# One VectorE product for a group of both layers, tower by tiles, layer 1 in two parts (DLRM tower with a compressed interaction network)

### Which function is being tuned?

```python
# x0 = e: (1024 samples b, 32 fields m, 16 dims d), gathered by ids
xk = x0
for W in (W0, W1, W2):                 # W: (32, hk_before, 64)
    xk = relu(einsum('bmd,bhd,mhk->bkd', x0, xk, W))
    outs.append(sum(xk, axis=2))       # over d
z = concatenate(outs, axis=1)          # (1024, 192)
h = concatenate([z, dense_ctx], axis=1)          # (1024, 208)
h = maximum(h @ W_top1 + b_top1, 0.0)            # (1024, 512)
h = maximum(h @ W_top2 + b_top2, 0.0)            # (1024, 256)
y = h @ W_top3
```

### Which lines change?

For a step in which layers 2 and 3 both have a pair, VectorE writes the two products of a group with one instruction of 4096 columns (`products_of_both`) in place of two of 2048. The two layers share one `xk` tensor and one pair of semaphores `z_ready` and `z_used`; so that the two slots of `xb` are read with a positive stride, the layers swap sides of `xk` and `z` in some steps (`side_of`). Layer 1 on TensorE comes in two parts, ahead of groups 1 and 2 (tiles 0 and 1; tiles 2, 3 and the squares), except in the steps that turn rows, where it comes in three as before. The tower works on tiles of 128 samples, not on parts of 256: a layer 1 unit has two blocks m, a layer 2 unit has one block m with all four k, and one unit comes ahead of group 3 in each step from step 10 on. GpSimd issues eight gathers a step from the fourth pair on, where it issued nine in four of the steps.

```diff
+    for tile in range(TILES - 1):
+        first = PPT * tile + 10
+        units = [(1, tile, (0, 1)), (1, tile, (2, 3)), (2, tile, (0,)), (2, tile, (1,))]
+        if tile < TILES - 2:
+            places = [(first + i, 3) for i in range(4)]
         else:
-            for i in range(2 * M2):
-                plan[first + M1, i] = (2, c, i // 2, 2 * (i % 2), 2)
-    plan[PAIRS + 3, 1] = (1, 3, None, 0, 2)
-    plan[PAIRS + 4, 1] = (2, 3, None, 0, M1)
+            places = [(PAIRS + 2, 1), (PAIRS + 2, 3), (PAIRS + 3, 2), (PAIRS + 4, 1)]
+        plan.update(zip(places, units))
...
-GATHERS = {DVE_PAIRS: TPC + 4} | {t: TPC + 1 for t in range(2 * PPT - 1, 3 * PPT - 1)}
+GATHERS = {DVE_PAIRS: TPC + 4}
...
-        h1 = sb("h1", [P128, M1, PART])
+        h1 = sb("h1", [P128, M1, P128])
...
-        xk = [pb(f"xk{n}", [P128, 2, COLS]) for n in (2, 3)]
+        xk_both = pb("xk", [P128, 2, 2, COLS])
+        xk = [xk_both[:, u, :, :] for u in range(2)]
...
-        z_ready = [sem("z2_ready"), sem("z3_ready")]
-        z_used = [sem("z2_used"), sem("z3_used")]
+        z_ready = sem("z_ready")
+        z_used = sem("z_used")
...
+        def made(p, g=0):
+
+            return GROUPS * (p - 3) + g
+
+        def side_of(n, p):
+
+            if in_range(p - 3) and in_range(p - 5):
+                later = (p - 3) % SLOTS > (p - 5) % SLOTS
+                return 1 - n if later else n
+            return n
+
+        def l1_parts(p):
+
+            if p <= PPT or p == PPT + 2:
+                return {2: range(L1_TILES)}
+            if p < 3 * PPT or p % PPT:
+                return {1: range(2), 2: range(2, L1_TILES)}
+            return {g: range(2 * g, min(2 * g + 2, L1_TILES)) for g in range(GROUPS - 1)}
...
-                wait(act, z_ready[n], GROUPS * (t - 1) + GROUPS // 2 * (u + 1))
+                p = t + 3 + 2 * n
+                wait(act, z_ready, made(p - 1, GROUPS // 2 * (u + 1)))
+                into = xk[u][:, side_of(n, p), :]
...
+            def products_of_both(p, g):
+
+                u, v0 = g // 2, GROUP * (g % 2)
+                (s2, loads), (s3, _) = load_of(p - 3), load_of(p - 5)
+                if u == 0:
+                    (wait_top if v0 else wait_low)(dve, p - 3)
+                if g % 2 == 0:
+                    for n in range(2):
+                        dve.wait_ge(xk_ready[n], 2 * (p - 3 - 2 * n) + u + 1)
+                src = xb[:, min(s2, s3), v0:v0 + GROUP, :]
+                src = bass.AP(src.tensor, src.offset,
+                              [list(src.ap[0]), [abs(s2 - s3) * MT * COLS, 2], [COLS, GROUP], [1, COLS]])
+
+                wait(dve, z_used, made(p, g) - 1)
+                nc.vector.tensor_tensor(z[:, :, g % 2, :, :], src,
+                                        xk[u].unsqueeze(2).broadcast_to([P128, 2, GROUP, COLS]),
+                                        ALU.mult).then_inc(z_ready, 1)
...
             def step(tile, j):
+                p = PPT * tile + j
                 for g in range(GROUPS):
-                    for n, lag in ((0, 3), (1, 5)):
-                        t = PPT * tile + j - lag
-                        if in_range(t):
-                            products(n, t, g)
+                    if in_range(p - 3) and in_range(p - 5):
+                        products_of_both(p, g)
+                    elif in_range(p - 3):
+                        products_alone(0, p, g)
+                    elif in_range(p - 5):
+                        products_alone(1, p, g)
...
+                for i, m in enumerate(ms):
+                    for k in range(2 if layer == 1 else M1):
+                        if layer == 1:
+                            rows_k = P128 if k == 0 else HID + DIM
+                            weight, data = wt1_sb[0:rows_k, k, bass.ts(m, P128)], zsum[k][0:rows_k, cols]
                         else:
...
+                            weight, data = wt2_sb[:, k, bass.ts(m, P128)], h1[:, k, :]
+                        last = nc.tensor.matmul(turned[:, bass.ts(i, P128)], weight, data, start=k == 0,
+                                                stop=k == (2 if layer == 1 else M1) - 1)
+                last.then_inc(part_done, 1)
...
             def both_layers(p, bank, g):
 
-                pe.wait_ge(z_ready[0], GROUPS * (p - 3) + g + 1)
-                pe.wait_ge(z_ready[1], GROUPS * (p - 5) + g + 1)
+                pe.wait_ge(z_ready, made(p, g) + 1)
                 for v in range(GROUP):
                     k = GROUP * g + v
                     for n in range(2):
                         last = nc.tensor.matmul(acc[bank][HID * n:HID * (n + 1), :], weights[n][:, k, :],
-                                                z[:, n, g % 2, v, :], start=k == 0, stop=k == 2 * MT - 1)
-                        if v == GROUP - 1:
-                            last.then_inc(z_used[n], 1)
+                                                z[:, side_of(n, p), g % 2, v, :], start=k == 0, stop=k == 2 * MT - 1)
+                last.then_inc(z_used, 1)
...
-                    if p < 2 * PPT:
-
-                        if g == 2:
-                            layer1(p - 2, j % 2)
-                    elif g < GROUPS - 1 and in_range(p - 2):
-                        layer1(p - 2, j % 2, range(2 * g, min(2 * g + 2, L1_TILES)))
+                    if g in l1_parts(p) and in_range(p - 2):
+                        layer1(p - 2, j % 2, l1_parts(p)[g])
```

More of the change, by code:

```diff
@@ L70 @@
 WARM_START, WARM_PICKED, WARM_LAYER2, WARM_BOTH = 16, 20, 20, 10
-PART = 2 * P128
-PARTS = [(0, PART), (PART, PART), (2 * PART, PART), (3 * PART, P128)]
 def tower_schedule():
     plan = {}
[L79 to L83, removed]
-            for i in range(2 * M2):
-                plan[first + M1 + i, 3] = (2, c, i // 2, 2 * (i % 2), 2)
-        else:
-            for i in range(2 * M2):
-                plan[first + M1, i] = (2, c, i // 2, 2 * (i % 2), 2)
-    plan[PAIRS + 3, 1] = (1, 3, None, 0, 2)
-    plan[PAIRS + 4, 1] = (2, 3, None, 0, M1)
+    for tile in range(TILES - 1):
[3 more added lines that the diff above has]
+            places = [(first + i, 3) for i in range(4)]
+        else:
+            places = [(PAIRS + 2, 1), (PAIRS + 2, 3), (PAIRS + 3, 2), (PAIRS + 4, 1)]
+        plan.update(zip(places, units))
     return plan
 TOWER = tower_schedule()
-GATHERS = {DVE_PAIRS: TPC + 4} | {t: TPC + 1 for t in range(2 * PPT - 1, 3 * PPT - 1)}
+GATHERS = {DVE_PAIRS: TPC + 4}
 def field_order(sizes):
@@ L206, in build_program @@
         h2_last = [xk[1][:, 1, 0:P128], acc1[:, 0:P128]]
-        y_early = [acc[1][0:1, 0:2 * PART], acc[1][QUAD:QUAD + 1, 0:PART + P128]]
+        y_early = [acc[1][0:1, :], acc[1][QUAD:QUAD + 1, 0:BATCH - P128 - COLS]]
         y_last = acc[0][0:1, 0:P128]
@@ L269, in parts_ended @@
         def parts_ended(p, g):
-            return sum(1 for at, (layer, c, m, k0, ks) in TOWER.items()
-                       if at < (p, g) and (layer == 1 or k0 + ks == M1))
+            return sum(1 for at in TOWER if at < (p, g))
+        def made(p, g=0):
[11 more added lines that the diff above has]
+            return {g: range(2 * g, min(2 * g + 2, L1_TILES)) for g in range(GROUPS - 1)}
         def steps(step, first=0):
@@ L355, in load_xb @@
                 if t >= SLOTS:
-                    sp.wait_ge(z_ready[1], GROUPS * (t - SLOTS) + product)
+                    sp.wait_ge(z_ready, made(t - SLOTS + 5, product))
                 src = wheel[t // PPT % 2, t % PPT, SHIFT[v0]:, :]
@@ L553, in spread @@
                 act.wait_ge(r_ready[n], t + 1)
-                wait(act, z_ready[n], GROUPS * (t - 1) + GROUPS // 2 * (u + 1))
+                p = t + 3 + 2 * n
+                wait(act, z_ready, made(p - 1, GROUPS // 2 * (u + 1)))
+                into = xk[u][:, side_of(n, p), :]
                 if u == 0:
                     for q in (0, 2):
-                        last = nc.scalar.activation(xk[n][QUAD * q:QUAD * (q + 2), 0, :], r[n][:, jj, :], ACT.Copy)
+                        last = nc.scalar.activation(into[QUAD * q:QUAD * (q + 2), :], r[n][:, jj, :], ACT.Copy)
                 else:
@@ L560, in spread @@
                         k0 = QUAD * ((q + 1) % 2)
-                        last = nc.scalar.activation(xk[n][QUAD * q:QUAD * (q + 1), 1, :], r[n][k0:k0 + QUAD, jj, :],
+                        last = nc.scalar.activation(into[QUAD * q:QUAD * (q + 1), :], r[n][k0:k0 + QUAD, jj, :],
                                                     ACT.Copy)
@@ L565, in tower_out @@
             def tower_out(p, g):
[L567 to L570, removed]
+                layer, tile, ms = TOWER[p, g]
                 act.wait_ge(part_done, parts_ended(p, g) + 1)
-                if layer == 1 and c == 0 and m == 0:
+                if layer == 1 and tile == 0:
                     act.wait_ge(tower_loaded, 16 * 7)
[L574 to L581, removed]
+                for i, m in enumerate(ms):
```

(101 more changed lines are left out.)

### What did one profiled run look like?

One profiled execution on the slowest core, in us unless ns is written; L12 is line 12 of the kernel. 1 busy time (PEld: TensorE's weight loads), 2 busy tenths in 40 slices (PEclk: granted clock), 3 DMA queues, 4 the chain that ended last, 5 costly groups with the idle time before them and its releaser, 6 DMA issues.

```text
span 631.0 us, 8822 instructions
## 1 busy us (share of the span) xinstructions
PE 597.0 (95%) x3210; PEld 255.0 (40%) x3210; DVE 590.6 (94%) x293; ACT 335.0 (53%) x599; POOL 438.3 (69%) x351
## 2 busy tenths in 40 slices
PE   7888988899999899999999999999999999998988
PEld 6755333333333334333333333333333333333355
DVE  5689999899999999999999999999999999999874
ACT  0345544566545456665555556666555555666242
POOL 7777888888888878888888888887883355320020
DMA  8587593248433644348433744347432724300000
GB/s 297 133 288 249 149 323 123 102 105 288 148 107 93 223 140 156 136 107 279 138 113 91 237 139 155 136 116 271 152 113 73 253 111 151 133 1 1 1 2 1
DMA packets 49054, 92.01 MB, mean 146 GB/s; under 512 B 12865, under 2 KB 35857, under 8 KB 40818
## 3 DMA queue, kind: packets, MB, share of 16 engines
q1 hardware_dynamic: 39554, 88.61, 41.4%
q0 software_dynamic: 7584, 1.96, 2.7%
q10 hardware_dynamic: 1872, 0.88, 0.6%
HBM read 81.70 MB, written 9.70 MB: 145 GB/s over the span
## 4 chain that ended last, share of the span: by engine, by line
PE 63%; POOL 16%; DMA 5%; issue 5%; DVE 5%; SPq 3%; ACT 1%; ACTq 0%; POOLq 0%; DVEq 0%
PE acc_l L860 47%; PE acc_l L845 8%; POOL rows L441 8%; POOL z L496 6%; DVE z L732 3%; PE turned L818 2%; DMA wheel<-lines 2%; PE turned L822 2%; POOL zacc L456 2%; SPq L322 2%; DMA x<-wheel 2%; PE acc_l L871 1%; DMA xb<-pack 1%; DVE rows L706 1%; SPq L366 1%
## 5 line engine op out<-in xcount | busy, mean ns | idle before, releaser
L732 DVE TENSOR_TENSOR z<-xb,xk 128x2048 f32<-128x2048 f32 x256 | 565.0, 2279 | 21.5 <-PE acc_l L860 12.4
L860 PE MATMUL acc_l<-z,w_sb 128*64 128x512 f32 x1920 | 435.6, 595 | 9.5 <-DVE z L732 8.3
L441 POOL DMA_INDIRECT rows<-tbl,ids_sb x224 | 216.1, 965 | 68.5 <-issue 66.8
L860 PEld LDWEIGHTS acc_l<-z,w_sb 128*64 128x64 f32 x1920 | 140.5, 137 | 244.6 <-issue 240.4
L496 POOL TENSOR_TENSOR z<-x,xb 128x2048 f32<-128x2048 f32 x29 | 132.5, 4569 | 43.2 <-DMA xb<-wheel 42.8
L561 ACT ACTIVATE xk<-r 32x512 f32<-32x512 f32 x256 | 151.6, 592 | 18.7 <-DVE z L732 14.9
L543 ACT ACTIVATE r<-acc_l 64x256 f32<-64x256 f32 x72 | 27.2, 377 | 184.0 <-PE acc_l L845 177.9
L845 PE MATMUL acc_l<-z,w_sb 128*64 128x256 f32 (+1 forms) x640 | 86.5, 384 | 9.2 <-POOL z L496 5.2
L557 ACT ACTIVATE xk<-r 64x512 f32<-64x512 f32 x128 | 76.2, 596 | 6.0 <-DVE z L732 3.5
L845 PEld LDWEIGHTS acc_l<-z,w_sb 128*64 128x64 f32 (+1 forms) x640 | 44.5, 135 | 74.8 <-issue 61.5
L456 POOL TENSOR_TENSOR zacc<-zacc,r 128x512 f32<-128x512 f32 (+1 forms) x31 | 39.6, 1279 | 42.2 <-ACT r L547 33.8
(11 more groups left out here) (67 smaller groups left out, 140.4 us busy)
## 6 DMA issues: line engine op xcount, KB each, us to landing
xb<-wheel SPq DMA_DIRECT2D x63, 1024.0 KB, 5.0
x<-wheel SPq DMA_DIRECT2D x124, 64.0 KB
rows<-tbl,ids_sb POOLq DMA_INDIRECT x237
wheel<-lines SPq DMA_DIRECT2D x12, 160.0 KB
wheel<-lines SPq DMA_DIRECT2D x7, 256.0 KB
wheel<-lines SPq DMA_DIRECT2D x7, 192.0 KB
wheel<-lines SPq DMA_DIRECT2D x6, 224.0 KB
xb<-pack SPq DMA_DIRECT2D x1, 1152.0 KB, 10.1
```

Of the source, the lines that this page charges most:

```text
L441: pool.indirect_dma_start(out=rows[:, tile % 2, n, :], out_offset=None, in_=tables[n], in_offset=bass.IndirectOffsetOnAxis(ap=ids_sb[:, n: ...
L732: nc.vector.tensor_tensor(z[:, n, g % 2, :, :], xb[:, s, v0:v0 + GROUP, :], xk[n][:, u, :].unsqueeze(1).broadcast_to([P128, GROUP, COLS]), ...
L860: last = nc.tensor.matmul(acc[bank][HID * n:HID * (n + 1), :], weights[n][:, k, :], z[:, n, g % 2, v, :], start=k == 0, stop=k == 2 * MT - 1)
```

### What were the times without the change?

| | value |
|---|---|
| median of 3 runs | 634.67 us (633.84 to 635.31) |
| the profiled execution's own time | 632.85 us |
| its span in the profile | 631.0 us |
| TensorE (PE) busy | 597.0 us, 95% |
| VectorE (DVE) busy | 590.6 us, 94% |
| GpSimd (POOL) busy | 438.3 us, 69% |
| ScalarE (ACT) busy | 335.0 us, 53% |
| granted TensorE clock, mean | 1.00 |

### Faster or slower?

Slower: a run takes 0.59% more time than it did.

The changed kernel takes 637.5 us (median of 13 runs, 635.04 to 639.33), the one before 633.84 us beside it (13 runs, 631.54 to 636.08). The ratio is 1.0059, with a 95% interval of 1.0044 to 1.0074: slower by about 0.6%. The profiled execution took 638.48 us, with a span of 636.7 us.

What follows compares the result with a forecast made beforehand. VectorE and TensorE together were taken to bound the kernel. Joining's 8.5 us gain, less 5 us for layer 1's lumps, plus 1.5 us from spread tower units, made about 5 us: 629.8 us, range 625.5 to 635.0 us.

Steps and rivals of the forecast that it cites:

- VectorE's and TensorE's needs are nearly the same where the change acts: From about 100 to 580 us, a step's eight VectorE products take 17.64 us, TensorE's work about 17.1 us, 17.35 with quarter turn.
- Joining saves 70 to 80 ns a group: In 120 groups with both layers, VectorE saves 8.5 to 9.5 us in all; TensorE can follow by at most 7 us.
- The two parts of layer 1 hold VectorE up: Before a group that a tower unit follows, layer 1's second lump delays VectorE 0.1 to 0.2 us a step, 3 to 5 us.
- Spreading the four tower units near the end: In one step near the end, where VectorE stood 2.04 us, spreading out four tower units gains about 1.5 us.
- Gathers stay off the path: GpSimd's gathers of rows were claimed not to hold up the kernel; no time was counted for them.
- The sum is 8.5 - 5 + 1.5: Whole kernel: joining's gain, less the layer 1 lumps' delay, plus the tower units' gain, comes to about 5 us faster.
- The way to the other side: Lumps and waiting for both copied inputs hold VectorE 0.4 us a step, 12 us: 637 us; slower by over 0.2%: chance 0.15.

### Why was the prediction wrong?

It was wrong: 629.8 us and faster were forecast, and the kernel came out slower, at 637.5 us against 633.8 us.

**The main cause.** The kernel works in steps of four groups; for each group VectorE makes a product and TensorE multiplies it with weights, and between groups TensorE does side work: layer 1, ahead of group 3 a unit of the tower, and once in four steps a turn of gathered rows (a step without a turn and not right after one is called ordinary). VectorE's products and TensorE's groups are tied by `z`, which holds two groups: a product may start only when TensorE has ended the group two before it. The change has TensorE do layer 1 in two parts, not three, and the second (1.54 us) stands one group ahead of the tower unit (1.09 us). A product's end (4.42 us after its start), three groups of about 3.5 us with these two between them, and the hand-overs make a loop of 17.95 us, and an ordinary step lasts that long, where VectorE needs 17.33 us and TensorE's own gapless sum is 17.42 us. With layer 1 alone put back to three parts, the changed kernel took 626.2 us (ratio to the kernel before 0.9876, 0.985 to 0.9902), with steps of 17.43 us: the two parts cost 11.3 us. With the two parts alone put into the kernel before, it took 639.96 us against 633.51. With the parts moved, at the same sizes, ahead of groups 0 and 1, the changed kernel took 629.0 us, and ahead of groups 0 and 2, where the big part is still one group ahead of the tower unit, 636.9 us.

Point by point:

- *VectorE's and TensorE's needs are nearly the same where the change acts.* Right. But I divided the 24.26 us of a row by its eleven products; the last one's own length has to be taken off first, (24.26 - 2.28) / 10 = 2.198 us, and eight make the 17.58 us that an ordinary step took. TensorE's sum I put at 17.1 us without a turn; with layer 1 in three parts it is 17.42 us, as a group takes 3.43 us only next to 64-column weights of 128 rows: one that is followed by 32-row or 128-column weights takes 3.53 to 3.58 us.
- *Joining saves 70 to 80 ns a group, 8.5 to 9.5 us in all, of which TensorE lets at most 7 us through.* VectorE's part was somewhat high: products follow each other every 4.33 us in the place of 2 x 2.198 us, 63 ns less a group, 7.6 us over 120 groups. The Trainium skill, page "VectorE: DVE Perf Modes", section on the TRN2 errata, says that for operands read from SBUF a large tile pays a fixed latency once and many small ones each time; the traces agree that there is such a cost, with these 63 ns for a product that reads one operand from SBUF and one from PSUM. What reached the end was wrong. The joined product alone left the time where it was (633.82 against 633.51 us, ratio 1.0000, 0.9983 to 1.0017): three of four steps stop at TensorE's 17.4 us, 0.18 us less than before, the step after a turn is 0.16 us longer, as one instruction has to wait for the copies of both layers (0.5 us idle), and the first step with joined products falls 1.2 us behind for the same reason.
- *The two parts of layer 1 hold VectorE up by 0.1 to 0.2 us a step, 3 to 5 us.* This is the step that failed first of all: with the other terms as they came out, 5 us here would have left the kernel faster. The mechanism was the one named, but it measured 0.52 us a step (17.95 against 17.43 us) and 11.3 us in all. I never added up the loop: the big part is 1.54 us and not 1.3, the group ahead of the tower unit 3.59 us and not 3.43, and the whole length of a product lies in the loop (4.42 us), not the 4.33 us at which products follow each other. Each is small, and a loop takes their sum.
- *Spreading the four tower units near the end gains about 1.5 us.* The direction was right, the size too small: over the last steps, from step 33 of 36 on, the changed kernel gained 4.8 us on the one before. The new tower plan, the changed gathers and the other placing of layer 1 in two early steps together are worth 7.6 us (633.8 us with the joined product alone, 626.2 us with these added). Before, ahead of one of these units TensorE waited 2.0 us for ScalarE, besides the work itself.
- *Gathers stay off the path.* Not in the profiled execution: at one early turn TensorE stood 2.92 us for ScalarE's copy of the rows, which had waited for the gathers' transfers; before, it stood 1.1 us there, and with layer 1 in three parts 1.3 us. Whether the change in the number of gathers adds to this wasn't tried. On the other hand step 8, in which TensorE had waited for GpSimd's product of layer 1, became 2.0 us shorter.
- *The sum is 8.5 - 5 + 1.5, about 5 us faster.* It took the joining at 8.5 us, though I had put the most that TensorE lets through at 7 us. Measured, the kernel goes from 633.8 us (before) to 633.8 us (with the joined product alone), to 626.2 us (with the tower plan, the gathers and those two early steps too) and to 637.5 us (with layer 1 in two parts): 0 + 7.6 - 11.3, so 3.7 us slower.
- *The way to the other side: 0.4 us a step from the two parts and from waiting for both copies, 637 us.* The direction came about, but that the number fits is partly luck. The two parts alone held a step by 0.52 us; that ordinary steps grew by only 0.37 us (17.95 against 17.58 us) is because without them a step would have taken 17.43 us. And what was gained against it came with the tower plan and not from the joining. Adding up the loop ahead of time would have shown the 17.95 us.

TensorE's clock is not the main cause. In the profiled execution it is granted at half for 6.8 us from 131 us on; it fell while TensorE stood 2.92 us for gathered rows, and stand and clock together make step 9 long, 4.9 us more than before. But the mean granted clock is below 1.0 in most runs of the kernel before as well (14 of the 22 beside the experiments). With a mean of 1.0 the kernel before took 631.6 to 633.0 us (8 runs, median 632.4), and the changed kernel 635.0 to 635.3 us (3 of its 13 runs), so some 2.9 of the 3.7 us are there without it.

### What carries over to other kernels?

Where two engines pass a buffer with two halves back and forth, each engine's sum isn't enough: add up the loop too, that is, here with four groups to a step, a product's whole length, the consumer's next three groups and everything that stands between them. Side work of the consumer should be spread so that no two large pieces fall between three groups in a row; here the same two parts took 629.0 or 636.9 us by their place, and 626.2 us when cut into three. And joining two instructions saves only the fixed cost of one (63 ns here), while the joined one waits for all inputs of both.

### What did the runs show of the hardware?

- A VectorE product of float32 with an operand in PSUM takes 2279 ns for 2048 columns and 4417 ns for 4096, 1.044 ns for each further column; without a wait between them such products follow each other 0.08 to 0.09 us sooner than their records are long.
- TensorE's matmul groups take longer next to weights of another shape: 16 float32 matmuls of 512 columns took 3.43 us among 64-column weights of 128 rows, 3.53 us ahead of 32-row weights and 3.58 us ahead of 128-column weights (start to start).
- A granted clock at half appeared while TensorE stood. The windows of the changed kernel, before, in and after that stretch (sum, then busy time of PE, PEld, DVE, ACT and POOL, granted clock, DMA share, GB/s):

```profile
118.00:129.00 11.00, 9.72 (x56) 4.13 (x52) 11.00 (x4) 3.54 (x6) 9.80 (x8) 1.00 0.07 19
131.00:137.70 6.70, 5.48 (x16) 2.05 (x18) 1.75 (x1) 4.84 (x9) 5.76 (x5) 0.50 0.43 99
138.00:150.00 12.00, 10.72 (x56) 4.09 (x54) 10.71 (x3) 5.67 (x10) 9.70 (x10) 1.00 0.78 245
```

The share 0.50 is the lower of the two levels, 1.2 GHz; TensorE had been idle from about 129.3 us to 132.2 us. The Trainium skill, page "TensorE: Matmul & The Clock Gate", Part 1, says that the throttled state is the default and that activity releases it. The rows agree: the clock fell in a stand of 2.92 us, and it was full again after 6.8 us, with TensorE busy from 132.2 us on.
